# Node filter of a four-layer graph network: four consecutive rows per partition in all loads and stores

### Which function is being tuned?

```python
agg = jax.ops.segment_sum(x_ij, idx_i, num_segments=n_atoms)
out = shifted_softplus(agg @ W_o1.T + b_o1)     # softplus(v) - log 2
out = out @ W_o2.T + b_o2
...
x = x + _L1_gnn_ref(h, ...)                     # the residual
```

### What was edited?

In every step, partition p held rows p, p + 128, p + 256 and p + 384 of the step's 512 rows; now it holds rows 4p to 4p + 3. The same assignment serves the sums, `x` and the store, and no other pass sees it. The last step's 160 rows go as one transfer over 40 partitions, where there were two transfers, and the waits that counted those two are changed with it.

```diff
     rest = N - (STEPS - 1) * T * P
+    assert rest % T == 0
...
-        return (i - s % slots) * (16 // slots) + 16 + (16 if isinstance(i, int) and i == STEPS - 1 else 0)
+        return (i - s % slots) * (16 // slots) + 16
...
     def move(sp, tile, s, rows, i, sem, width, store=False):
 
-        if isinstance(i, int) and i == STEPS - 1:
-            lo = i * T * P
-            parts = [(tile[:, s, 0, 0:width], rows[lo:lo + P, 0:width]), (tile[0:rest - P, s, 1, 0:width], rows[lo + P:N, 0:width])]
-        else:
-            parts = [(tile[:, s, :, 0:width], rows[bass.ds(i * T * P, T * P), 0:width].rearrange("(t p) w -> p t w", p=P))]
-        for on_chip, dram in parts:
-            sp.dma_start(*((dram, on_chip) if store else (on_chip, dram))).then_inc(sem, 16)
+        n = rest if isinstance(i, int) and i == STEPS - 1 else T * P
+        on_chip = tile[0:n // T, s, :, 0:width]
+        dram = rows[bass.ds(i * T * P, n), 0:width].rearrange("(p t) w -> p t w", t=T)
+        sp.dma_start(*((dram, on_chip) if store else (on_chip, dram))).then_inc(sem, 16)
...
             def add_bias(i, s):
-                take(pool, s_x[s], 32 if isinstance(i, int) and i == STEPS - 1 else 16)
+                take(pool, s_x[s], 16)
```

### What does the profiler show before the change?

The page is one execution under the profiler, slowest core; times in us unless marked ns, Lnnn a source line. Parts: engine busy times, 40 slices in busy tenths (PEclk is TensorE's granted clock), DMA queues, the critical chain, the costliest instruction groups (busy, mean ns, idle before and its releaser), DMA issues. The chain is left out here.

```text
span 4841.2 us, 125232 instructions
## 1 busy us (share of the span) xinstructions
PE 4195.8 (87%) x28688; PEld 3616.5 (75%) x28689; DVE 3929.2 (81%) x13164; ACT 3067.3 (63%) x8460; POOL 3232.8 (67%) x3407
## 2 busy tenths in 40 slices
PE   1899999899999777777777775999969999969998
PEld 1899999799999755666656663666658888858886
DVE  4899999466666588888888884999969999958887
ACT  0899999444444355555555553999955555558886
POOL 1777776466666278888888884444478888657774
PEclk7899999899999877666677666999979999989999
DMA  1677777688888544444444444999958888879997
GB/s 57 196 245 245 245 245 240 172 246 242 243 243 243 151 66 65 64 64 63 65 65 64 64 65 85 299 299 299 298 123 197 196 196 196 191 178 250 249 249 192
DMA packets 1472493, 865.87 MB, mean 179 GB/s; under 512 B 136140, under 2 KB 1415919, under 8 KB 1472343
## 3 DMA queue, kind: packets, MB, share of 16 engines
q1 hardware_dynamic: 1353175, 707.52, 52.9%
q0 software_dynamic: 119168, 156.70, 19.2%
HBM read 525.25 MB, written 338.63 MB: 178 GB/s over the span
## 5 line engine op out<-in xcount | busy, mean ns | idle before, releaser
L1245 DVE TENSOR_TENSOR select<-lane,place 128x1024 f32<-128x1024 f32 x784 | 955.1, 1219 | 22.6 <-PEq L118 14.8
L614 POOL DMA_INDIRECT sums<-summed,sidx x392 | 633.2, 1615 | 147.9 <-issue 117.0
L1539 POOL DMA_INDIRECT stage<-table,src_col x392 | 435.8, 1112 | 300.5 <-PE ps_a L1609 198.7
L1318 POOL DMA_INDIRECT stage<-x,src_col x392 | 445.2, 1136 | 278.0 <-issue 140.3
L1693 POOL DMA_INDIRECT stage<-table,src_col x392 | 496.0, 1265 | 100.6 <-issue 82.6
L606 POOL DMA_INDIRECT rows<-table,dst_col x392 | 398.8, 1017 | 200.8 <-issue 115.8
L729 ACT ACTIVATE h<-rows,shift,rstd 128x128 f32<-128x128 f32 x392 | 171.8, 485 | 548.4 <-DVE shift L646 548.4
L1901 POOL DMA_INDIRECT stage<-table,src_col x392 | 406.6, 1037 | 130.8 <-issue 129.0
L1477 PE MATMUL ps_c<-ring,select 128*128 x3136 | 479.1, 275 | 0.0
L1631 PE MATMUL ps_c<-ring,select 128*128 x3136 | 478.2, 275 | 0.0
L1854 PEld LDWEIGHTS ps_c<-ring,select 128*128 128x128 f32 x3136 | 382.0, 192 | 95.2 <-issue 95.2
(11 more groups left out here) (237 smaller groups left out, 11990.1 us busy)
## 6 DMA issues: line engine op xcount, KB each, us to landing
table<-y SPq DMA_DIRECT2D x390, 264.0 KB, 5.3
node_x<-table SPq DMA_DIRECT2D x390, 264.0 KB, 4.0
table<-y SPq DMA_DIRECT2D x390, 256.0 KB, 2.7
sums<-zeros SPq DMA_DIRECT2D x195, 264.0 KB
agg<-sums SPq DMA_DIRECT2D x195, 264.0 KB, 5.2
node_x<-x SPq DMA_DIRECT2D x195, 256.0 KB, 3.0
node_x<-table SPq DMA_DIRECT2D x195, 256.0 KB, 3.5
res<-x SPq DMA_DIRECT2D x195, 256.0 KB, 3.1
```

The source lines that it names most:

```text
L614: pool.indirect_dma_start(out=sums, out_offset=bass.IndirectOffsetOnAxis(ap=sidx[:, s, q:q + 1], axis=0), in_=summed[:, s, q, :], in_offse ...
L1245: return v.tensor_tensor(select[:, slot, :, :], k.lane[:, :].unsqueeze(1).to_broadcast([P, T * B, P]), k.place[:, bass.ds(i * T * B, T * B ...
L1318: pool.indirect_dma_start(out=stage[:, s, q, :], out_offset=None, in_=table, in_offset=bass.IndirectOffsetOnAxis(ap=k.src_col[:, e * B + q ...
L1539: pool.indirect_dma_start(out=stage[:, s, q, :], out_offset=None, in_=table, in_offset=bass.IndirectOffsetOnAxis(ap=k.src_col[:, e * B + q ...
```

### What were the times without the change?

| | before |
|---|---|
| median of 3 runs | 4840.45 us (4839.67 to 4844.76) |
| profiled execution, its own time | 4842.99 us |
| span in its profile | 4841.2 us |
| busy, share of the span: PE, DVE, ACT, POOL | 87%, 81%, 63%, 67% |
| DMA packets, data | 1472493, 865.87 MB |
| node filter, 3200 to 3300 us: DVE, ACT, PE, POOL busy | 96.56, 95.32, 92.48, 48.17 us of 100 |
| same stretch: granted TensorE clock, DMA rate | 1.00 of full speed, 300 GB/s |

### Did it help?

About level: a run takes 0.45% more time than it did.

The kernel with the change took 4862.25 us (median of 5 runs, 4859.74 to 4866.78) against 4839.76 us beside it: slower by 22.5 us, a ratio of 1.0045 with a 95% interval of 1.003 to 1.006. The range given ended at 4872 us, so it holds the time; the direction was wrong.

The account below looks back on a forecast made before the run. The prediction took ScalarE to bound the node filter, held back slightly by VectorE's blocked copy; removing 0.06 us x 196 steps = 12 us of idle time capped the gain. It forecast 4829 us, range 4812 to 4872.

Parts of the forecast that it names:

- DMA moves much but does not pace it: Node filter: a load lands 5.3 us after issue, and with four buffers a step may wait far longer.
- ScalarE paces: Node filter, 2.68 us steps: ScalarE idled only 7.0 of 300 us before its first softplus pass, 0.06 us a step.
- a gain of 12 us, hardly over 20: Node filter: gain capped by ScalarE's idle time, 0.06 us x 196 steps = 12 us.
- That moves the addition away from the copy: Node filter: x landing one to two microseconds sooner shifts GpSimd's bias addition off VectorE's copy L927, blocked some 0.45 us a step.
- x stays in 512-byte pieces: Load of x: its rows skip four pad columns, so only the sums and the store get 2,112-byte runs.
- The way to the other side: Node filter: x lands at about 3 us, addition hits the copy one step earlier; 3.0 us steps, 4900 us; slower: chance 0.23.

### Why was the prediction wrong?

**The main cause.** The change made the node filter slower because GpSimd's bias addition, which starts when the residual x has landed, now starts at another and more scattered time in VectorE's round, where it holds VectorE's two tiny operations for longer in all. The degree operation went from 187 to 319 ns, VectorE was full in both kernels, and so the step grew by 0.125 us, from 2.68 to 2.80: 24.5 us over 196 steps, for 22.5 us measured. One wait that fixes when the addition starts, with the transfers in the change's long pieces, brought the kernel to 4817.89 us, and leaving the addition out to 4812.7 us, both beside 4837.75 us for the old kernel in the same comparison. What moved the additions is not taken apart: x landed 3.5 us after its issue instead of 5.3, and the issues themselves came at other times.

**"DMA moves much but does not pace it": wrong.** The prediction argued so from a landing time of 5.3 us and four buffers. With the addition left out of the old kernel, so that nothing held VectorE, the step stayed at 2.68 us and TensorE waited 45.1 of 300 us for the sums, at an unchanged 300 GB/s. A sign of it stood in the waits of SyncE, which show no engine that it waited for in the old kernel. In the new one, from 3150 to 3450 us:

```profile
SPq L864 <- DVE y L926: 97.7, 105, 2.2
```

There SyncE waits for VectorE's results in nearly every step: its issues, which take 0.34 us each by the timeline where they took 0.60 before, now follow VectorE.

**"ScalarE paces" and a gain of 12 us, hardly over 20: near as a ceiling, wrong as a description.** The 12 us came from ScalarE's idle time before one pass, 0.06 us a step. VectorE, with what it was held, and the transfers filled the old step at the same time. With the long pieces and the addition's start fixed, ScalarE was busy for 292.6 of 300 us, the step was 2.56 us, and the kernel lay 20 us under the old one (25 us with the addition left out): a ceiling was there, somewhat higher than the sum, but the change alone did not reach it.

**"That moves the addition away from the copy": the step that failed.** The prediction expected that a load of x landing one to two microseconds sooner would free the copy. That the tiny copy waits for the addition's end was read rightly. But the new place of the additions was not worked out against the whole round of VectorE, in which the addition of 1.3 us meets the copy or the degree operation unless it starts in the right part. In the old kernel, 81 of 111 additions from 3150 to 3450 us began 0.25 to 1.0 us after VectorE had finished a step, beside the softplus pass and the start of the operation behind it; in the new one 32 of 106 did, and the others were spread over the round. The copy was still held in 81 of 107 steps and kept its mean, 636 ns against 633, and the degree operation was held in 25 of 106 instead of 6 of 112.

**"x stays in 512-byte pieces": wrong.** The trace counts about three times 128 data packets a step and none between 512 B and 2 KB, so x moves in 2 KB as well. It landed 1.8 us sooner, within the one to two microseconds forecast; the forecast gave a shorter queue as the only reason, so this number came out right with a part of its working wrong.

**The way to the other side** (x at 3 us, the addition upon the copy one step earlier, 60 us lost) had the right direction and the right engine, but not the operation: the added hold fell on the degree operation and not on the copy, the additions were scattered, not locked, and the step grew by 0.125 us and not by 0.3. The range reached up to 4872 us with no working for a loss of this kind, so that the time lies inside it is luck.

### What carries over to other kernels?

When two engines exclude each other on some operations, a faster transfer that starts one of them is a change of timing before it is a gain; look for tiny operations whose mean is several times what the same shape takes elsewhere, and whose ends coincide with another engine's. Fix the start of the intruding operation to a harmless place by one wait on the engine that it disturbs: here that turned a loss of 22 us into a gain of 20, each against the old kernel measured beside it. And before an engine is named as the pacer, take its waits away in thought and ask what would be waited for next: two limits can stand at the same height, with only one of them in the list of waits.

### What did the runs show of the hardware?

The exclusion goes both ways. A 128x4 copy of 0.16 us lasted up to 1.27 us beside the addition, and the addition lasted 1656 ns instead of 1299 when it began just behind the start of VectorE's softplus pass, which reads two tiles from SBUF. With no wait fixing the start, the additions of the old kernel show the same: those that began within 0.35 us of the start of that pass lasted 1.47 to 1.63 us, those that began outside the pass 1.27 to 1.29. The two large VectorE operations that read PSUM kept 751 and 680 ns while additions ran beside them.

The Trainium skill states this on the page "SBUF — State Buffer", section "SBUF: two separate sides": GpSimd shares a port pair with VectorE, taken as a lock for the whole instruction by whichever starts first, against VectorE's two-port modes and, where the GpSimd instruction reads SBUF, its operations with two SBUF inputs. The trace agrees: in the kernel before, all 106 copies longer than 0.25 us ended with the addition. The Trainium skill's same page, section "Who interferes with whom", says that copies and tensor-scalar operations can enter a two-port mode; no run here shows the mode itself.

Short pieces have their price too: with the addition left out, 528- and 512-byte pieces carried 300 GB/s and made engines wait, while runs of 2 KB carried 312 GB/s with no engine waiting for a transfer. The 312 is what a step of 2.56 us asked for, and no limit of the transfers was reached in that run.
